# The first tile's down projection as seven 2x2 block products instead of plain blocks

**Trace summary.** The page is one execution under the profiler, slowest core; times in us unless marked ns, Lnnn a source line. Parts: engine busy times, 40 slices in busy tenths (PEclk is TensorE's granted clock), DMA queues, the critical chain, the costliest instruction groups (busy, mean ns, idle before and its releaser), DMA issues.

```text
span 1138.8 us, 24169 instructions; the slowest of 8 cores (1131.7 to 1138.8 us)
## 1 busy us (share of the span) xinstructions
PE 1109.9 (97%) x7864; PEld 767.5 (67%) x7864; DVE 786.9 (69%) x1094; ACT 379.1 (33%) x749; POOL 680.2 (60%) x597
## 2 busy tenths in 40 slices
PE   5999999899999999999999999999999999999997
PEld 3454445787478864888558884688747885488843
DVE  4466827789778676776758767687667767677653
ACT  4153033232343324433324333343234332343311
POOL 3252649785257863578464873558735785457846
PEclk9999999999999999999999999999999999999999
DMA  8999981798579778788579785787857886878713
GB/s 260 286 264 240 316 216 47 226 296 283 125 265 261 246 234 211 242 264 254 188 205 295 253 283 134 266 264 261 271 160 246 265 256 203 232 256 257 246 66 130
DMA packets 89819, 264.02 MB, mean 232 GB/s; under 512 B 36576, under 2 KB 36576, under 8 KB 84576
## 3 DMA queue, kind: packets, MB, share of 16 engines
q1 hardware_dynamic: 84288, 237.04, 67.1%
q0 software_dynamic: 2096, 13.89, 5.5%
q10 hardware_dynamic: 3312, 11.55, 2.7%
HBM read 229.95 MB, written 29.62 MB: 228 GB/s over the span
## 4 chain that ended last, share of the span: by engine, by line
PE 87%; DVE 4%; DMA 3%; ACT 2%; issue 1%; POOLq 1%; DVEq 1%; ACTq 0%
PE pb L506 44%; PE pb L622 17%; PE pb L431 6%; PE pb L566 6%; PE pb L486 4%; PE pb L602 4%; PE pb L417 3%; DMA sums<-wbuf 3%; DVE stats L934 2%; PE pb L556 1%; PE pb L363 1%; ACT xnb L708 1%; ACT L693 1%; DMA xbuf<-xe 1%; POOLq L1574 1%
## 5 line engine op out<-in xcount | busy, mean ns | idle before, releaser
L506 PE MATMUL pb<-tsum,wbuf 128*128 128x256 f16 x2688 | 321.7, 273 | 0.1
L506 PEld LDWEIGHTS pb<-tsum,wbuf 128*128 128x128 f16 x2688 | 262.8, 98 | 31.9 <-issue 0.4
L506 PE MATMUL pb<-xnbT,wbuf 128*128 128x256 f16 x2016 | 249.0, 273 | 4.4 <-DVE u L1199 4.4
L506 PEld LDWEIGHTS pb<-xnbT,wbuf 128*128 128x128 f16 x2016 | 197.3, 98 | 28.9 <-issue 5.3
L1573 POOL TENSOR_TENSOR c<-c,s_sb 128x512 bf16<-128x512 bf16 x64 | 82.7, 1292 | 157.7 <-ACT c L873 149.6
L1506 POOL TENSOR_TENSOR wbuf<-wbuf 128x1024 f16<-128x1024 f16 x77 | 163.6, 2125 | 9.2 <-DMA wbuf<-wgb_t 7.5
L1514 POOL TENSOR_TENSOR hbT<-c,silu 128x256 f16<-128x256 f32 x84 | 59.1, 704 | 140.5 <-ACT silu L803 140.5
L803 ACT ACTIVATE silu<-c 128x256 bf16<-128x256 f32 x252 | 103.8, 412 | 110.4 <-DVE c L1199 102.8
L1199 DVE SCALAR_TENSOR_TENSOR c<-pb,pu 128x512 f32<-128x512 f32 x168 | 112.7, 687 | 12.1 <-PE pb L506 9.5
L622 PE MATMUL pb<-wbuf,hbT 128*128 128x512 f16 x504 | 111.9, 379 | 1.0 <-ACT pu L838 0.7
L803 ACT ACTIVATE silu<-pb 128x256 bf16<-128x256 f32 x84 | 32.2, 383 | 211.1 <-PE pb L506 196.3
(11 more groups left out here) (145 smaller groups left out, 1476.1 us busy)
## 6 DMA issues: line engine op xcount, KB each, us to landing
wbuf<-sums SPq DMA_DIRECT2D x84, 768.0 KB, 5.8
wbuf<-wgb_t SPq DMA_DIRECT2D x84, 512.0 KB, 5.8
wbuf<-wd_t SPq DMA_DIRECT2D x21, 1536.0 KB, 11.1
wbuf<-wga_t SPq DMA_DIRECT2D x84, 256.0 KB, 5.5
hbT<-winq SPq DMA_DIRECT2D x24, 768.0 KB, 6.5
out<-xbuf SPq DMA_DIRECT2D x27, 512.0 KB, 10.2
xbuf<-xe SPq DMA_DIRECT2D x6, 2048.0 KB, 12.7
wdfull<-wgu_t SPq DMA_DIRECT2D x11, 1024.0 KB, 17.4
```

What stands on the lines that cost most here:

```text
L506: ins = eng.matmul(bank[:, half * 256:half * 256 + 256], w[:, half * 512 + kc * 128:half * 512 + kc * 128 + 128], rhs(kc), start=(first an ...
```

**Starting point.**

| what | value |
|---|---|
| time, median of 3 runs (range) | 1140.16 us (1139.52 to 1140.56) |
| profiled execution, span of the slowest core | 1138.8 us (cores 1131.7 to 1138.8) |
| busy: PE / DVE / ACT / POOL | 97% / 69% / 33% / 60% |
| granted TensorE clock, mean of this core | 0.997 |
| 137 to 179 us: PE / DVE / POOL busy | 42.00 / 18.69 / 25.08 us of 42 |
| 179 to 196 us: PE / DVE / POOL busy | 17.00 / 12.01 / 15.55 us of 17 |
| 196 to 310 us: PE / DVE / POOL busy | 109.81 / 93.88 / 70.35 us of 114 |

**Computes.**

```python
xn = layernorm(x)
u = gamma * (xn @ W_in.T + b_in)
h[t] = lam * h[t-1] + u[t]                 # lam = exp(lambda_log), scan over time
s = h @ W_out.T + b_out + xn
f = silu(xn @ w_gate.T / 127) * (xn @ w_up.T / 127)    # 1024 -> 3072
g = silu(f @ w_down.T / 127)                           # 3072 -> 1024
out = x + s * g
```

**Change tried.** Tile 1's down stage becomes the seven-product form. Its weight sums T1 and T2 are formed on VectorE during the output projection and just behind it, in the two weight slots `wbuf`, which are free until tile 2's groups load; T4 follows inside the down stage, T3 on GpSimd. The down weights come in another order in memory so that the blocks needed first land first. T1 is copied into `wdfull` and T2 is formed again there in tile 2, for the later tiles. The statistics of tile 2's rows move ahead of the output projection, between the last two groups of tile 1. The sums of W_in move from GpSimd in tile 1 to VectorE between groups 1 to 4 of tile 2, in the hidden tile's second half and in `s_sb`, and their stores to ScalarE's queue there. The loads of tile 2's first two weight slots wait until `wbuf` is free again. The stores of tile 1's output and its eight SiLUs follow the pattern of the later tiles.

```diff
-W11, W21, W12, W22 = range(4)
-T1, T4, T3, T2 = range(4)
-NTW = 1 + 12 + 4
+W12, W11, W22, W21 = range(4)
+T3, T1, T2, T4 = range(4)
+N_T1, N_T2, N_T4, N_T1S, NTW = 4, 8, 9, 10, 14
 Q4, Q1, Q2, Q6, Q7, Q5, Q3 = range(7)
+QFIRST = (Q1, Q2, Q6, Q7, Q4, Q5, Q3)
 KW = 3
...
-    win_sum = [c[:, :].bitcast(F16) for c in (c21, u4, c22, c12)], [tsum[:, i * D:(i + 1) * D] for i in range(4)]
+    win_sum = ([hbT[:, (6 + i) * D:(7 + i) * D] for i in range(4)],
+               [s_sb[:, :].bitcast(F16)[:, i * D:(i + 1) * D] for i in range(4)])
+    wtmp = {T1: wbuf[0], T2: wbuf[1]}
...
-        def plain_down(b):
-            m, n = b // 2, b % 2
-            if b < 2:
-                eng.wait_ge(s_sev, n_s(1, 6 + b))
-            for c in range(NHC):
-                i = (2 * n + c // 12) * 12 + c % 12
-                if i % 8 == 0:
-                    eng.wait_ge(s_wd[i // 8], 16)
-                if b == BORD[0] and c == 0:
-                    eng.wait_ge(s_d, last_d(end(1)))
-                ins = eng.matmul(
-                    pb[b][:, 0:512],
-                    h4[:, c // 12, m // 2, c % 12, m % 2 * 128:m % 2 * 128 + 128],
-                    wblk(2 * n + c // 12, c % 12),
-                    start=(c == 0), stop=(c == NHC - 1))
-            ins.then_inc(s_down, 1)
...
+            if k == 1:
+                for i in (1, 2):
+                    eng.wait_ge(s_wd[i], 16)
+                for m in range(2):
+                    product(m, 4, a11, stay(W11), True)
+                for i in (4, 5):
+                    eng.wait_ge(s_wd[i], 16)
+                for m in range(2):
+                    eng.wait_ge(s_cp, n_cp(1, m))
+                    product(m, 4, a12, stay(W21), False)
+                eng.wait_ge(s_hs, n_hs(1, 2))
+                eng.wait_ge(s_tw, N_T2)
+                for m in range(2):
+                    product(m, 6, s2, lambda c: wtmp[T2][:, c * 512:(c + 1) * 512], True)
+                eng.wait_ge(s_hs, n_hs(1, 3))
+                eng.wait_ge(s_t3, 12)
+                for m in range(2):
+                    eng.wait_ge(s_e, n_e(1, E_U2 + m))
+                    product(m, 6, s3, stay(T3), True)
+                eng.wait_ge(s_tw, N_T4)
+                for m in range(2):
+                    product(m, 2, a22, stay(T4), True)
+                eng.wait_ge(s_sev, n_s(1, 7))
+                eng.wait_ge(s_tw, N_T1S)
+                for m in range(2):
+                    product(m, 0, s1, stay(T1), True)
+                for m in range(2):
+                    eng.wait_ge(s_e, n_e(1, E_C22A + m))
+                    product(m, 0, s4, stay(W22), False)
+                return
...
-            for b in BORD:
-                plain_down(b)
+            down(k)
...
@@ scalar_prog: before group g of tile 2 ends
+                    if k == 2 and g in (3, 6):
+                        store_in(g // 6)
...
-        def weight_tokens(dst, a, b, op, c, n):
-            eng.tensor_tensor(wblk(dst, c, n), wblk(a, c, n), wblk(b, c, n), op).then_inc(s_tw, 1)
-        def first_down():
-            eng.wait_ge(s_down, 4)
-            for i in range(3, 6):
-                eng.wait_ge(s_wd[i], 16)
-            weight_tokens(T1, W12, W11, ALU.subtract, 0, 12)
-        def late_weights(i):
-            eng.wait_ge(s_t3, i + 1)
-            weight_tokens(T2, W22, T1, ALU.subtract, i, 1)
-        def last_weights(i):
-            eng.drain()
-            weight_tokens(T4, W21, T2, ALU.subtract, 3 * i, 3)
+        def first_t1(i):
+            c = 3 * i
+            if i == 0:
+                for j in range(3):
+                    eng.wait_ge(s_wd[j], 16)
+                eng.wait_ge(s_st[0], 16 * (NG // 4))
+            if i == 2:
+                eng.wait_ge(s_st[2], 16 * (NG // 4))
+            eng.tensor_sub(wtmp[T1][:, c * 512:(c + 3) * 512], wblk(W12, c, 3),
+                           wblk(W11, c, 3)).then_inc(s_tw, 1)
+        def first_t2(i):
+            c = 3 * i
+            if i == 0:
+                eng.wait_ge(s_wd[3], 16)
+                eng.wait_ge(s_st[1], 16 * (NG // 4))
+                eng.drain()
+            if i == 2:
+                eng.wait_ge(s_wd[4], 16)
+                eng.wait_ge(s_st[3], 16 * (NG // 4))
+            eng.tensor_sub(wtmp[T2][:, c * 512:(c + 3) * 512], wblk(W22, c, 3),
+                           wtmp[T1][:, c * 512:(c + 3) * 512]).then_inc(s_tw, 1)
+        def first_t4():
+            eng.wait_ge(s_down, n_q(1, Q2, 1))
+            eng.wait_ge(s_wd[5], 16)
+            eng.tensor_sub(wblk(T4, 0, 12), wblk(W21, 0, 12), wtmp[T2][:, 0:6144]).then_inc(s_tw, 1)
+        def keep_t1():
+            eng.wait_ge(s_down, n_q(1, Q1, 1))
+            eng.tensor_copy(wblk(T1, 0, 12), wtmp[T1][:, 0:6144]).then_inc(s_tw, 1)
+        def keep_t2(i):
+            eng.wait_ge(s_down, last_down(1))
+            eng.wait_ge(s_t3, 12)
+            eng.tensor_sub(wblk(T2, 3 * i, 3), wblk(W22, 3 * i, 3),
+                           wblk(T1, 3 * i, 3)).then_inc(s_tw, 1)
+        def win_sums(d, half):
+            whole = lambda p: winT[:, (4 * d + p) * D:(4 * d + p + 1) * D]
+            w2, w1, w3, w4 = win_sum[d]
+            if half == 0:
+                eng.wait_ge(s_win, 16)
+                eng.tensor_add(w1, whole(W_A21), whole(W_A22)).then_inc(s_is, 1)
+                eng.tensor_sub(w3, whole(W_A11), whole(W_A21)).then_inc(s_is, 1)
+            else:
+                eng.tensor_sub(w2, w1, whole(W_A11)).then_inc(s_is, 1)
+                eng.drain()
+                eng.tensor_sub(w4, whole(W_A12), w2).then_inc(s_is, 1)
...
@@ vector_prog, down(k): behind the fourth weighted token operand, ahead of the evictions of Q6
+            if k == 1:
+                first_t4()
             for m in range(2):
                 eng.wait_ge(s_cp, n_cp(k, m))
                 eng.wait_ge(s_down, n_q(k, Q6, m))
                 add(pu[m], 6 + m, pu[m])
-            if k < NT:
+            if k == 1:
+                keep_t1()
+            elif k < NT:
                 residual(k + 1)
...
@@ vector_prog, main loop
-                    if k == 2:
-                        late_weights(g)
+                    if k == 2 and 1 <= g <= 4:
+                        win_sums((g - 1) // 2, (g - 1) % 2)
+                    if k == 2 and 5 <= g <= 8:
+                        keep_t2(g - 5)
                     continue
                 if g == G_WTR:
                     eng.wait_ge(s_tr, n_tr(0, 1))
                 if g >= G_WIN:
                     for ec in SCANS[g - G_WIN]:
                         scan(1, ec)
+                if g == NG - 2:
+                    wait_x(eng, 2)
+                    for i in range(2):
+                        bn_half(2, i)
+                if g == NG - 1:
+                    for i in range(2, 8):
+                        bn_half(2, i)
             if k == 1:
                 save_carry(1)
+                aggr(2, 0, 4)
                 eng.wait_ge(s_u, n_u(0, 7))
-            else:
-                eng.wait_ge(s_comb, 8 * (k - 1))
+                for b in range(8):
+                    s_evict(1, b)
+                    if b == 0:
+                        rstd(2, 0, 4)
+                    if 2 <= b < 6:
+                        first_t1(b - 2)
+                    if b >= 6:
+                        first_t2(b - 6)
+                h_sum(1, 1)
+                first_t2(2)
+                first_t2(3)
+                h_sum(1, 2)
+                down(1)
+                continue
+            eng.wait_ge(s_comb, 8 * (k - 1))
             if k < NT:
                 wait_x(eng, k + 1)
+            if k == 2:
+                eng.wait_ge(s_iss[1], 48)
             if k >= KW:
                 out_evict(k, 0)
                 if k < NT:
@@ -1302,24 +1373,15 @@
             for b in range(8):
                 if k < KW:
                     s_evict(k, b)
-                if k == 2 and b % 2 == 0:
-                    last_weights(b // 2)
                 if k < NT and (b or k < KW):
                     bn_half(k + 1, b)
             if k < NT:
                 aggr(k + 1, 0, 4)
-            if k >= 2:
-                h_sum(k, 1)
+            h_sum(k, 1)
             if k < NT:
                 rstd(k + 1, 0, 4)
-            if k == 1:
-                for i in range(4):
-                    token_sum(2, i)
-                first_down()
-                fourth_sum(2)
-            else:
-                h_sum(k, 2)
-                down(k)
+            h_sum(k, 2)
+            down(k)
         eng.wait_ge(s_dsilu, n_b(NT, 3) + 1)
         blk = slice(D + 768, 2 * D)
         eng.tensor_mul(gslab[3][:, 256:512], gslab[3][:, 256:512], s_sb[:, blk])
...
@@ gpsimd_prog
         def third_weights(i):
+            eng.wait_ge(s_tw, i // 3 + 1)
+            if i % 8 == 0:
+                eng.wait_ge(s_wd[3 + i // 8], 16)
             eng.tensor_sub(wblk(T3, i), wblk(W22, i), wblk(W12, i)).then_inc(s_t3, 1)
...
-        eng.wait_ge(s_carry, n_carry(1))
-        win_sums(0)
```

(66 more changed lines are left out.)

1 line of the change is left out of this document (removed).

**Estimate beforehand.** TensorE was taken to bound the kernel. The terms -5.1 + 4.5 + 0.7 + 2.3 + 1.0 - 2.5 + 0.5 gave +1.4 us, no change by the 0.2% bound: 1141.5 us, range 1137.5 to 1145.5.

**Effect.** Change in run time: +1.3%.

The changed kernel takes 1154.81 us as median of 4 runs (1153.49 to 1155.94), against 1139.84 us (1139.28 to 1140.56) for the kernel before beside it: ratio 1.0128, 95% interval 1.0116 to 1.0140. That is slower by 15 us, where no change was forecast. The span of the slowest core in the profiled execution is 1152.9 us, with TensorE busy for 1111.9 us (96%), VectorE 807.6, GpSimd 675.3; it is core 7, where before it was core 3.

A forecast was written before the change was run, and what follows sets the result against it.

The forecast's parts named there:

- tile 2 comes out about even: Tile 2: taking twelve small passes out and putting larger ones in is about even, perhaps 0.5 us worse.
- The saving: Tile 1's down stage: 168 matmuls instead of 192, all on the path, about 5.1 us less.
- Six statistics and the reciprocal ahead of the evictions: Tile 1's output projection: TensorE waits about 4.5 us for statistics; the reciprocal, waiting for ScalarE, adds 0.7 us.
- Waits in the down stage: Tile 1's down stage: fourth product pair waits 1.5 to 3 us for T4, third perhaps 1 us for late sums.
- What comes back at the scans: Tile 2's scans: GpSimd's combining and residuals mostly done earlier, so an estimated 2.5 us of TensorE's 3.38 us gap returns.
- The rival named in the prediction: Output projection, down stage: VectorE's sums wait for GpSimd passes, both stall, 1145 us; slower by over 0.2% had 0.36.

The follow-up runs named there:

- the four edits: Changed kernel with statistics in group 8, T4 behind two evictions, W_in sums mostly left out, their second stores one group sooner: 1146.27 us, ratio 1.0037.

**Why the prediction was wrong.**

The prediction was no change (1141.5 us, at most 1145.5); measured were 1154.81 us, 15 us slower. The step that failed worst is that tile 2 comes out about even.

**Main cause.** The change saves 24 matmuls, about 5.2 us, and pays for it with VectorE passes that stand in order ahead of evictions and operands TensorE waits for, in three places. Tile 1's output projection got 5.8 us longer, its down stage 3.1 us longer in spite of the saving, the twelve groups of tile 2 7.2 us longer. Moving only the eight row statistics and their aggregation into a stretch where VectorE had been idle took the output projection from 19.62 back to 13.81 us and the kernel to 1150.61 us (ratio to the kernel before 1.0075 instead of 1.0128). With that, the pass of T4 behind the evictions, the sums of W_in mostly left out and their stores one group sooner, it was at 1146.27 us (ratio 1.0037).

**The saving: right.** The prediction took 5.1 us off for 24 fewer matmuls. Plain down took 41.44 us, and in the traces the stage with seven products is 36.26 us plus TensorE's waits and slow clock.

**The lower clock: no term for it.** The sum took each wait at its own length. Behind the wait of 3.94 us in the output projection the clock, granted at 0.51 to 0.64 for some 4 us, cost 1.7 us more, and behind the wait of 4.62 us in the down stage 2.3 us more.

**Six statistics and the reciprocal ahead of the evictions: right on the statistics, by luck near in size.** They were to cost 4.5 and 0.7 us; the stage got 5.8 us longer. The statistics made a wait of 3.94 us. The reciprocal cost nothing on seven cores (0.47 us on one): with only the statistics moved away it still stood behind the first eviction, and the stage took 13.81 us on every core. The slow clock filled the place of this term.

**Waits in the down stage: right in mechanism, mis-sized.** "1.5 to 3 us" for T4 and "perhaps 1 us" for the late sums were 4.62 and 1.46 us, with 2.3 us of halved clock behind: 8.4 us against the 3.3 of the sum. The 4.30 us of T4 was in the rows; the lateness of everything ahead of it was not summed. Cutting GpSimd's T3 passes to a sixteenth brought the hidden sums from 2.53 to 1.76 us each, the first wait to nothing, the second to 1.71 us, and the stage to 38.13 us; T4's pass put behind the evictions instead, the second wait was 0.40 us and the stage 38.63. VectorE's order and the slowing beside GpSimd are thus both needed for the long wait. By the Trainium skill, page "SBUF — State Buffer", section "Who interferes with whom", a VectorE instruction with two inputs in SBUF contends with a GpSimd instruction that reads SBUF; these sums have two such inputs, and the lengths with and without T3 (2.53 and 1.76 us) agree.

**What comes back at the scans: right in size on one core, not in mechanism.** The prediction gave 2.5 us back because GpSimd would have combined tile 1's output mostly earlier. On the core with a wait of 3.38 us before it is 0.98 us after, 2.4 us less; the median core got 0.8 us back, as its group 0 went from 8.07 to 7.29 us. And GpSimd was later, not earlier: on the slowest cores its last combine ended 73.3 us behind the start of tile 1's output projection before the change (199.17 - 125.87) and 78.2 us after (202.08 - 123.90). The wait shrank as TensorE was later still, by its own new waits. With T4's pass moved behind the evictions the down stage fell to 38.63 us, the wait rose to 3.5 us and more with a slow clock behind it, groups 0 and 1 took 4.2 us more, the groups from 6 on 1.7 us more, and the kernel was no faster (1156.86 us). With T3 on GpSimd mostly left out the down stage was as short (38.13 us), the combines ended 71.2 us behind that start, and the wait stayed at 0.96 us. So in these runs the gain in the down stage was kept only where GpSimd was relieved of T3 as well.

**Tile 2 "about even, perhaps 0.5 us worse": wrong, and the largest miss.** The step compared busy time, twelve small passes out against larger ones in. What counts is one group. Measured from the start of the added passes to the next eviction, 2.24 us of added work (a piece of T2) stopped TensorE for 0.33 us, 2.76 and 3.05 us (two sums of W_in) for 0.85 and 1.14: by these figures each group of 6.1 us had room for about 1.9 us more on VectorE (an estimate). Four groups in a row waited 0.85 to 1.14 us and took 5.1 us more together, and the next three waited 0.33 to 0.39 us. With the sums of W_in cut to 64 of 1024 columns, the four groups took 25.76 us instead of 29.54.

The sums' stores, which had run in tile 1, now stood beside the weight stream of a stretch in which the DMA engines were 92% busy already. With the four edits, and so without VectorE's long waits, weights took 9.3 us to land instead of 6.5 before the change; with the stores' bulk moved away as well they landed in 7.1 us and the waits for them vanished. With the sums of W_in alone left out, 2.0 of the 3.8 us gained were lost again in later groups, to waits for weights and for GpSimd's sums of them. In the changed kernel as it stands the waits for weights went just as well with the second group of stores one group sooner (twelve groups 81.48 us) as with the bulk of all stores moved away (81.85 us). The prediction had no term for traffic at all.

The rival named in the prediction, contention with GpSimd that stalls TensorE in the output projection and the down stage for 1145 us, held in the down stage only, where it made the first wait and 2.9 of the 4.6 us of the second. In the output projection the weight sums cost nothing. What stays open is how the kernel's time splits over the cores: a few us of it follow from when a core's output projection starts, 122.8 to 130.0 us in the kernel before, which no experiment touched.

**What to carry to other kernels.**

Work moved onto an engine that is 69% busy isn't free because it is on average idle: lay its passes out in order between the two events that the busiest engine waits for, with their lengths beside the other engine's work, and do it per group, not per tile. When a wait is removed, ask what stood behind it: here the scans with GpSimd's combines took back 4.2 of 5.9 us, and later waits, for weights beside the moved stores among them, 2.0 of 3.8 us. In this kernel a wait of about 4 us on TensorE cost 5.6 to 6.9 us (3.94 + 1.7, 4.62 + 2.3), as the matmuls behind it ran at half clock.

**What the runs showed of the hardware.**

- The granted clock fell to 0.50 to 0.64 around TensorE's waits of 3.94 us, 4.62 us, and twice 1.5 us with 8 matmuls between, and 1.7, 2.3 and 1.7 us were lost behind them (12.21 - 10.52, 12.80 - 10.52 and 4.45 - 2.78 us). After the waits of 1.1 us in groups 2 to 5 it stayed at 1.00, and after a single wait of 1.71 us 48 matmuls still took 10.52 us.
- Eight scans took 14.19 us or 16.03 us with the same operands; the longer time came where GpSimd's combines lasted beyond the end of the scans, the shorter where they ended 3.4 us ahead of it.
- Twelve T3 passes on GpSimd took 22.93 us in the changed kernel, 1.9 us each, beside VectorE's weight sums, and 13.8 us (1.15 us each) before the change between the groups of tile 2. VectorE's sums of 128x3072 took 2.53 us beside them and 1.76 us without them, so both engines lose.
